# Causal attention on two cores a batch: from an interleaved token split masked on TensorE to 128-token blocks masked by contraction rows and GpSimd

## What was changed

Tokens are dealt to the partners in alternating blocks of 128, where they alternated one by one. In a pair of diagonal tiles the own tile is then a plain triangle, and the partner's is either wholly hidden or wholly allowed. The transposed scores lose their mask matmul. The partner's tile is hidden by 8 more contraction rows, one for each pair (98 rows become 106): -2^100 in the keys that are hidden, 1 in the queries of that pair; they are loaded from constants and stay. The own triangle is cut out of the exponentials by an affine_select on GpSimd, over 4 heads x 128 columns, 4 in a unit, 32 in all. The planner knows the new steps. The mask on the row maxima remains a matmul.

```diff
+FAR = -(2.0 ** 100)
+PAIRS = S // (PARTNERS * P)
...
-Q_ROWS = 3 * DH + ONES_ROWS
+MAX_ROWS = 3 * DH + ONES_ROWS
+
+Q_ROWS = MAX_ROWS + PAIRS
...
+def triangular(g, t):
+    return not off_diagonal(g, t) and t % PARTNERS == 0
...
             out += [("st", hg, g, t, h) for h in range(HG)]
+            out += [("cut", hg, g, t)] if triangular(g, t) else []
             out += [("add", hg, g, t) for some in sum_groups(g) if t in some[1:]]
...
+    def wait_probs(eng, hg, g, t):
+
+        if triangular(g, t):
+            eng.wait_ge(cut_done, nth["cut", hg, g, t])
+        else:
+            eng.wait_ge(exp_done, nth["st", hg, g, t, HG - 1])
+
+    def cut(pool, zero, hg, g, t):
+        c0 = first_query(g, t)
+        pool.wait_ge(exp_done, nth["st", hg, g, t, HG - 1])
+        block = probs[:, tile_at[hg, g, t] % PROB_SLOTS, :, c0:c0 + P]
+        pool.affine_select(block, block, [[0, HG], [1, P]], ALU.is_ge, zero, base=0, channel_multiplier=-1)\
+            .then_inc(cut_done, 1)
...
+    def load_pairs(sp, a):
+
+        for tile, source, n_tok in ((k_sb[a], pairs["k"], S), (q_sb[a], pairs["q"], OWN)):
+            sp.dma_start(tile[MAX_ROWS:Q_ROWS, :, :].bitcast(F32),
+                         source.unsqueeze(1).broadcast_to([PAIRS, HG, n_tok])).then_inc(pairs_in[a], 16)
...
-        c0, diagonal = first_query(g, t), not off_diagonal(g, t)
+        c0 = first_query(g, t)
         out = ps[:, ST_BANKS[n % len(ST_BANKS)], :]
         mm = pe.matmul(out[:, c0:GTOK], k_sb[a][:, h, P * t:P * t + P], q_sb[a][:, h, GTOK * g + c0:GTOK * g + GTOK],
-                       start=True, stop=not diagonal)
-        if diagonal:
-            partner = t % PARTNERS
-            mm = pe.matmul(out[:, c0:c0 + P], ident_bf[:, :], masks_bf[:, 1, P * partner:P * partner + P],
-                           start=False, stop=True)
+                       start=True, stop=True)
         mm.then_inc(st_done, 1)
...
-        pe.wait_ge(exp_done, nth["st", hg, g, t, HG - 1])
+        wait_probs(pe, hg, g, t)
         c0 = first_query(g, t)
         for h in range(HG):
             lane = slice(DH * h, DH * h + DH)
...
-            pe = self.hold("pe", ready, width / 2370.0 + (0 if off_diagonal(g, t) else 0.06))
+            pe = self.hold("pe", ready, width / 2370.0)
...
+        elif kind == "cut":
+            hg, g, t = x[1:]
+            done = self.hold("pool", self.at("st", hg, g, t, HG - 1), 0.1 + HG * P / 456.0)
...
-    tokens = np.arange(S).reshape(S // (PARTNERS * P), P, PARTNERS).swapaxes(1, 2)
+    tokens = np.arange(S).reshape(PAIRS, PARTNERS, P)
     return np.roll(tokens, -part, axis=1).reshape(S)
```

More of the change, by code:

```diff
@@ L160, in first_steps, with norms_and_projections @@
     return out
-def norms_and_projections(nc, sem, small, ps, w, x_in_all, x_mid, q_t, k_t, v_all):
+def norms_and_projections(nc, sem, small, ps, w, x_in_all, x_mid, pairs, q_t, k_t, v_all):
     steps = first_steps()
@@ L190, in norms_and_projections @@
         rope = sb("rope", [P, 2, GT, 2, 2, DH])
-        masks32 = sb("masks32", [P, 2, PARTNERS * P])
+        masks32 = sb("masks32", [P, PARTNERS * P])
         qkv = sb("qkv", [P, GT, 3 * D])
@@ L214, in norms_and_projections @@
         rope_in = [sem("rope_in0"), sem("rope_in1")]
+        pairs_kept = sem("pairs_kept")
         rope_mul, rope_done = sem("rope_mul"), sem("rope_done")
@@ L275, in sync_part @@
             sp.dma_start(bias[:, :], w["b_qkv"].partition_broadcast(P)).then_inc(bias_in, 16)
-            sp.dma_start(masks32[:, :, :], w["masks"]).then_inc(masks_in, 16)
+            sp.dma_start(masks32[:, :], w["masks"]).then_inc(masks_in, 16)
             load_rope(0, 0)
             load_rope(1, 1)
+            for n in pairs:
+                sp.dma_start(pairs[n], w[n + "_pairs"]).then_inc(pairs_kept, 16)
             def store_qk(g, some):
@@ L476, in masks @@
                 act.copy(ident_bf[:, :], ident[:, :]).then_inc(masks_set, 1)
-                act.copy(masks_bf[:, :, :], masks32[:, :, :]).then_inc(masks_set, 1)
+                act.copy(masks_bf[:, :], masks32[:, :]).then_inc(masks_set, 1)
             def norm(g, n):
@@ L671, in projected, with pairs_stored @@
             eng.wait_ge(q_free, Q_BANKS + KG * len(q_uses))
+        def pairs_stored(eng):
+            eng.wait_ge(pairs_kept, 2 * 16)
         def banks_free(eng):
@@ L690, in norms_and_projections @@
                 "values_stored": values_stored, "heads_stored": heads_stored, "masks_ready": masks_ready,
-                "banks_free": banks_free, "stored": stored}
+                "banks_free": banks_free, "stored": stored, "pairs_stored": pairs_stored}
 M_BANKS, ST_BANKS = (0, 1, 2), (3, 4, 5)
@@ L808, in tensor_time, with attention @@
     return whole * (GTOK - first_query(*step[2:4])) / GTOK if whole else 0.0
-def attention(nc, sem, steps, before, consts, ps, w, q_t, k_t, v_all, yt_all, memory):
+def attention(nc, sem, steps, before, consts, ps, w, pairs, q_t, k_t, v_all, yt_all, memory):
     count, nth = {}, {}
@@ L843, in attention @@
     chunk_max, neg_max, neg_parts = (consts[n] for n in ("chunk_max", "neg_max", "neg_parts"))
-    ones_set = sem("ones_set")
+    ones_set, pairs_in = sem("ones_set"), [sem("pairs_in0"), sem("pairs_in1")]
     qk_in = [[sem("qk_in%d_%d" % (a, g)) for g in range(QG)] for a in range(2)]
@@ L851, in attention @@
     adds_done = {engine: sem("adds_done_" + engine) for engine in ("gpsimd", "vector")}
-    tile_used = sem("tile_used")
+    tile_used, cut_done = sem("tile_used"), sem("cut_done")
     y_taken, inverted = sem("y_taken"), sem("inverted")
@@ L905, in load_first_operands @@
     def load_first_operands(sp):
+        before["pairs_stored"](sp)
         before["normalised"](sp)
@@ L909, in load_first_operands @@
         load_qk(sp, 0, 0)
+        load_pairs(sp, 0)
     def sync_part(sp, load_last_weights):
@@ L919, in sync_part @@
         load_last_weights(sp)
+        load_pairs(sp, 1)
         for g in range(QG):
@@ L944, in gpsimd_start @@
             keys = slice(g * S // QG, (g + 1) * S // QG)
-            pool.memset(k_sb[0][3 * DH:Q_ROWS, :, keys].bitcast(F32), 1.0).then_inc(ones_set, 1)
+            pool.memset(k_sb[0][3 * DH:MAX_ROWS, :, keys].bitcast(F32), 1.0).then_inc(ones_set, 1)
         before["projected"](pool)
         pool.wait_ge(ones_set, 1 + QG)
-        pool.memset(k_sb[1][3 * DH:Q_ROWS, :, :].bitcast(F32), 1.0).then_inc(ones_set, 1)
+        pool.memset(k_sb[1][3 * DH:MAX_ROWS, :, :].bitcast(F32), 1.0).then_inc(ones_set, 1)
         pool.wait_ge(ones_set, 2 + QG)
@@ L963, in add @@
                 eng.wait_ge(sums_used, n - SUM_SLOTS + 1)
+            wait_probs(eng, hg, g, t - 1)
             source = probs[:, tile_at[hg, g, t - 1] % PROB_SLOTS, :, c0:]
@@ L967, in add @@
             source = out
-        eng.wait_ge(exp_done, nth["st", hg, g, t, HG - 1])
+        wait_probs(eng, hg, g, t)
         eng.tensor_tensor(out, source, probs[:, tile_at[x] % PROB_SLOTS, :, c0:], ALU.add)\
@@ L1000, in chunk @@
         if diagonal:
-            mm = pe.matmul(bank[:, width - PARTNERS * P:width], ident_bf[:, :], masks_bf[:, 0, :],
+            mm = pe.matmul(bank[:, width - PARTNERS * P:width], ident_bf[:, :], masks_bf[:, :],
                            start=False, stop=True)
@@ L1020, in scores_t @@
             pe.wait_ge(ones_set, ROWS_SET[hg, g])
+            pe.wait_ge(pairs_in[hg % 2], 2 * 16)
         if t == 0:
@@ L1085, in scalar_step @@
             act.wait_ge(scored, n + 1)
-            act.copy(q_sb[hg % 2][3 * DH:Q_ROWS, h, GTOK * g:GTOK * g + GTOK],
+            act.copy(q_sb[hg % 2][3 * DH:MAX_ROWS, h, GTOK * g:GTOK * g + GTOK],
                      ps[0:ONES_ROWS, M_BANKS[n % len(M_BANKS)], :]).then_inc(rows_taken, 1)
@@ L1149, in attention @@
     return {"sync": sync_part, "load_first_operands": load_first_operands, "gpsimd_start": gpsimd_start,
-            "add": add, "divide": divide, "tensor_step": tensor_step,
+            "add": add, "cut": cut, "divide": divide, "tensor_step": tensor_step,
             "scalar_step": scalar_step,
@@ L1254, in ready @@
             hg, g, t = x[1:]
-            ready = self.at("st", hg, g, t, HG - 1)
+            ready = max(self.at("st", hg, g, t, HG - 1), self.at("cut", hg, g, t))
             if t == 0:
@@ L1262, in ready @@
         if kind == "den":
-            return 0.0
+            return self.at("cut", *x[1:])
         if kind in FINAL_TENSOR_TIME:
@@ L1318, in take @@
             done = self.st_banks[n] = self.hold("act", max(pe, self.slots[self.slot_of[x[1:4]]]), 0.05 + width / 1200.0)
+        elif kind == "cut":
+            hg, g, t = x[1:]
+            done = self.hold("pool", self.at("st", hg, g, t, HG - 1), 0.1 + HG * P / 456.0)
+            slot = self.slot_of[hg, g, t]
+            self.slots[slot] = max(self.slots[slot], done)
         elif kind == "add":
@@ L1325, in take @@
                 self.done["slot", hg, g, some[0]] = self.group_slot
```

(23 more changed lines are left out.)

## The computation

```python
def attn(x, Wqkv, bqkv, Wproj, bproj):          # H = 16 heads, DH = 32
    qkv = (x @ Wqkv.T + bqkv).reshape(b, t, H, 3 * DH).transpose(0, 2, 1, 3)
    q, k, v = jnp.split(qkv, 3, axis=-1)
    q = q * rope + _rotate(q) * (1.0 - rope)
    k = k * rope + _rotate(k) * (1.0 - rope)
    att = jnp.einsum('bhtd,bhsd->bhts', q, k) * (1.0 / math.sqrt(DH))
    att = jnp.where(jnp.tril(jnp.ones((t, t), dtype=bool)), att, -jnp.inf)
    y = jnp.einsum('bhts,bhsd->bhtd', jax.nn.softmax(att, axis=-1), v)
    return y.transpose(0, 2, 1, 3).reshape(b, t, d) @ Wproj.T + bproj

x = x + 0.5 * ffn(layernorm(x))
x = x + attn(layernorm(x), Wqkv, bqkv, Wproj, bproj)
x = x + 0.5 * ffn(layernorm(x))
```

## Where the time went without the edit

| | |
|---|---|
| time, median of 3 runs | 732.7 us (730.57 to 733.33) |
| span of the profiled execution, slowest core | 731.9 us (cores 713.7 to 731.9) |
| busy: PE, DVE, ACT, POOL | 620.9, 473.3, 295.8, 261.5 us |
| 330 to 680 us (five stretches of 70): PE busy | 66.4, 62.0, 62.9, 62.3, 64.5 us |
| the same: POOL busy | 36.5, 42.4, 27.5, 37.7, 13.2 us |
| the same: granted PE clock, share of full | 0.81, 0.93, 0.98, 0.95, 1.00 |
| chain of waits: PE in all, L1028, L1032 | 62%, 9%, 2% of the span |

### Its profile

One profiled execution on the slowest core, in us unless ns is written; L12 is line 12 of the kernel. 1 busy time (PEld: TensorE's weight loads), 2 busy tenths in 40 slices (PEclk: granted clock), 3 DMA queues, 4 the chain that ended last, 5 costly groups with the idle time before them and its releaser, 6 DMA issues.

```text
span 731.9 us, 9456 instructions; the slowest of 8 cores (713.7 to 731.9 us)
## 1 busy us (share of the span) xinstructions
PE 620.9 (85%) x3600; PEld 370.9 (51%) x3600; DVE 473.3 (65%) x864; ACT 295.8 (40%) x621; POOL 261.5 (36%) x117
## 2 busy tenths in 40 slices
PE   2679898988869839998999889998978988999685
PEld 1336666677658514544445444454433544465453
DVE  4866976564535727798567576776777582955662
ACT  2443243120200204254545355454634365545654
POOL 0342410615246502128741347515366355500000
PEclk9979999999988657877789999999999999999799
DMA  8711353352591899500002940019500042000002
GB/s 212 229 46 41 91 155 115 99 175 57 168 187 52 187 208 191 116 1 14 1 1 47 203 97 1 0 21 206 121 0 1 1 131 86 1 1 1 0 30 86
DMA packets 55772, 61.89 MB, mean 85 GB/s; under 512 B 4144, under 2 KB 39216, under 8 KB 55728
## 3 DMA queue, kind: packets, MB, share of 16 engines
q1 hardware_dynamic: 55728, 61.30, 33.7%
HBM read 38.74 MB, written 22.54 MB: 84 GB/s over the span
## 4 chain that ended last, share of the span: by engine, by line
PE 62%; DVE 15%; DMA 10%; ACT 7%; SPq 3%; issue 2%; POOL 1%; ACTq 0%; POOLq 0%; DVEq 0%
PE ps L437 12%; PE ps L998 10%; PE ps L1028 9%; PE ps L1049 8%; DMA s_q<-q_t 6%; PE ps L1065 4%; DVE s_neg_parts L1139 4%; DVE s_chunk_max L1121 3%; PE ps L1576 3%; SPq L896 3%; PE ps L1010 2%; PE ps L1032 2%; PE ps L425 2%; DVE s_y_den L1147 2%; DMA f_x_sb<-in_x 2%
## 5 line engine op out<-in xcount | busy, mean ns | idle before, releaser
L1121 DVE TENSOR_REDUCE s_chunk_max<-ps 128x1 f32<-128x512 f32 (+1 forms) x320 | 193.5, 638 | 105.4 <-PE ps L998 64.6
L1103 ACT ACTIVATE s_probs<-ps 128x512 f32<-128x512 f32 (+3 forms) x384 | 168.6, 494 | 178.4 <-PE ps L1032 117.5
L998 PE MATMUL ps<-s_k,s_q 96*128 96x512 f32 (+1 forms) x320 | 139.6, 481 | 43.2 <-DVE s_chunk_max L1121 21.6
L1028 PE MATMUL ps<-s_q,s_k 98*128 98x512 f32 (+3 forms) x384 | 140.7, 416 | 4.8 <-ACT s_probs L1103 4.4
L437 PE MATMUL ps<-f_w_mm,f_xt 128*128 128x512 f32 x480 | 120.7, 406 | 3.5 <-DVE f_xt L584 3.5
L998 PEld LDWEIGHTS ps<-s_k,s_q 96*128 96x128 f32 x320 | 66.0, 217 | 102.2 <-DVE s_chunk_max L1121 52.1
L969 POOL TENSOR_TENSOR s_sums<-s_probs 128x2048 f32<-128x2048 f32 (+1 forms) x20 | 83.3, 4170 | 77.3 <-ACT s_probs L1103 77.3
L352 POOL TENSOR_TENSOR f_products<-f_qkv,f_rope 128x512 f32<-128x512 f32 x48 | 60.5, 1290 | 127.3 <-DVE f_qkv L614 124.1
L437 PEld LDWEIGHTS ps<-f_w_mm,f_xt 128*128 128x128 f32 x480 | 91.9, 195 | 25.0 <-DVE f_xt L584 5.1
L1028 PEld LDWEIGHTS ps<-s_q,s_k 98*128 98x128 f32 x384 | 78.5, 210 | 38.2 <-ACT s_probs L1103 20.3
L1049 PE MATMUL ps<-s_probs,s_v 128*32 128x512 f32 (+3 forms) x768 | 88.6, 535 | 2.7 <-ACT s_probs L1103 2.7
(11 more groups left out here) (102 smaller groups left out, 729.7 us busy)
## 6 DMA issues: line engine op xcount, KB each, us to landing
s_k<-k_t SPq DMA_DIRECT2D x24, 512.0 KB, 13.3
k_t<-f_qk_parts SPq DMA_DIRECT2D x32, 256.0 KB, 3.5
s_q<-q_t SPq DMA_DIRECT2D x24, 256.0 KB, 15.4
q_t<-f_qk_parts SPq DMA_DIRECT2D x16, 256.0 KB, 3.4
v_all<-f_qkv SPq DMA_DIRECT2D x4, 1024.0 KB, 5.8
s_v<-v_all SPq DMA_DIRECT2D x8, 512.0 KB, 15.9
f_x_sb<-in_x SPq DMA_DIRECT2D x3, 1024.0 KB, 7.4
f_qkv<-in_w_qkv SPq DMA_DIRECT2D x4, 768.0 KB, 13.4
```

The source lines that it names most:

```text
L998: mm = pe.matmul(bank[:, 0:width], q_sb[a][0:3 * DH, h, row:row + P], k_sb[a][0:3 * DH, h, GTOK * c:GTOK * c + width], start=True, stop=no ...
L1028: mm = pe.matmul(out[:, c0:GTOK], k_sb[a][:, h, P * t:P * t + P], q_sb[a][:, h, GTOK * g + c0:GTOK * g + GTOK], start=True, stop=not diagonal)
L1103: act.activation(probs[:, tile % PROB_SLOTS, h, c0:GTOK], ps[:, ST_BANKS[n % len(ST_BANKS)], c0:GTOK], ACT.Exp)\
L1121: dve.tensor_reduce(chunk_max[:, row_slot[hg, g, h], r, c:c + 1], ps[:, M_BANKS[n % len(M_BANKS)], 0:chunk_width(g, r, c)], AX_X, ALU.max)\
```

## On the chip

The edit cost 1.2% of the run time.

The changed kernel takes 741.7 us (median of 4 runs, 739.69 to 745.92) against 733.0 us before (median of 4): 1.0115 of the time, 95% interval 1.007 to 1.016. It is slower. Some executions show the cores of one die at a lower granted clock and a longer time; the ratios here leave these out, and one kernel further down has a single time left and so no ratio.

The account below looks back on a forecast made before the run. TensorE was taken to set the pace, with 62% of the span by the chain of waits. From 732.7 us, less 23 for the masks, plus 10 for the selections' delays, came about 720 us, range 706 to 737.

Parts of the forecast that it names:

- The delays of the selections: On GpSimd, between exponentials and their product with the values: 0 to 2 us per tile, mostly filled, charged 0.3 us each.
- The masks: On TensorE, 256 identity matmuls adding the mask to transposed scores: removal saves 0.09 us each (0.05 to 0.14), 23 us.
- the chain of waits: Over the whole span, it gives TensorE 62%, and the line of the mask matmuls 2%, 14.6 us.
- The selections: On GpSimd, 32 selections of 128x512 elements, about 41 us of its idle time, charged 10 us in all.
- the place that I had named: Third tile of short units: its selection stuck on GpSimd behind division and addition, two additions running 8 us on end.
- The other side: Selections behind GpSimd's division and additions stall TensorE over 32 us, masks worth only 15 us: about 750 us; slower 0.22.

Follow-up runs that it names:

- one kernel further down: The changed kernel with a planner that counts the selections' GpSimd time and the lower score price, but not the wait for selections: a single time, 726.0 us.

## Looking back

### Why the prediction was wrong

The forecast was 720 us: 732.7 less 23 us for 256 masks off TensorE, plus 10 us for waits on 32 selections. The kernel took 741.7 us. The steps measured one by one come to some 13 us off for the masks, 5 us on for the selections (with the eight extra contraction rows), and 17 us on for the new order of instructions: 733 - 13 + 5 + 17, about 742.

- **The main cause is the order of instructions, and the step that failed is that the sum had no term for it.** The diff also changes the planner, which lays down ahead of time what each engine does in which sequence; the prediction took that order as given. With the selections in its clock the planner believes that GpSimd is 5 us behind at the first diagonal tile of the first long unit (16 key tiles), where the trace shows 1.5 us. There and in the two long units after it, it puts 12 or 13 row-maximum chunks (score matmuls whose only use is a maximum that VectorE reduces) ahead of that tile's product with the values, where 3 or 4 stood. With the old order kept, the same change took 0.9885 of the time before; in its own order it took 1.0115. The old kernel, masks and all, took 1.0312 in the new order. Gathering 12 chunks at that one place of each of the three units in the old order took the changed kernel from 0.9885 to 1.0049, and a planner that counts the wait for a selection in the short units (8 key tiles) alone gave 0.9956. So the cluster is some 1.6% of the 2.3%, 12 of 17 us, give or take 0.6%; what the rest of the order costs is not told apart.
- **The delays of the selections were to be "most of them filled by the next scores and by row-maximum chunks"; the new order fills them at a loss.** The chunks are no filler beyond a few: each needs a reduction on VectorE (0.68 us for one alone), there are three banks for them, and 12 reductions took 7.07 us on end. In that time ScalarE had no scores for 6.6 us, and the product that the chunks were to bridge started 6.6 us after its selection was done. TensorE, held to the pace of those reductions, came down from a granted clock of 1.00 to 0.50, the lower of its two levels (1.2 GHz), and eight matmuls took 1.94 us where they take 1.07. The Trainium skill (TensorE: Matmul & The Clock Gate, Part 1) says that an activity monitor sets the clock by how busy the array has lately been, between these two levels. The trace shows the fall, with 1.00, 0.86 and 0.50 in three stretches of 5 us, but its records have TensorE busy 4.43 and 4.70 us of the first two, so they do not show what the monitor counts. How much of the 12 us is the lower clock and how much the wait on VectorE no run tells apart: over 250 to 700 us the clock was 0.86 to 0.88 on the eight cores of the changed kernel, and 0.87 to 0.92 with the same work in the old order.
- **The masks: right in kind, over-sized in the old order.** I took 0.09 us each, between 0.05 and 0.14 us. Leaving out the masks alone in the old order saved 13 us, 0.051 us each (0.027 to 0.075), the low end, and close to the 14.6 us that the chain of waits gave to their line. In the new order, without selections, leaving them out saved 22 us, 0.086 us each; the intervals do not settle whether the two differ. In the changed kernel one score matmul of 128 columns follows the last by about 0.125 us, against 0.19 us with a mask.
- **The selections: about the right size.** I charged 10 us. In the old order the kernel with selections took 0.9885 and the one with neither masks nor selections 0.9822: 0.6% or 4.6 us, with intervals that leave anything up to 1.6%. In the new order leaving them out saved 1.0%, 7.5 us. Of the three waits of the slowest core two are at the place that I had named, the third tile of a short unit, and one is at the fifth tile of the last short unit. In the first of them the selection started 5 us after its exponentials, behind the division and an addition, and TensorE waited 3.05 us.
- **The other side was named with the wrong reason.** I had put down 750 us, should the selections stall TensorE for 1 us and more at each of 32 tiles. On the slowest core TensorE waited for them in three places, 9.9 us in all. In the old order the change took 0.9885, about 724.6 us, inside the range and 5 us from the forecast. That nearness is in part luck, as two terms err against each other: the masks were worth 10 us less than I had put down, and the selections seem to have cost 5 us less.

### What to carry to other kernels

Where a planner orders the engines' work from a table of costs, a new step in that table is a second change, and it can outweigh the first: run the new work in the old order and the old work in the new order, before either is judged. A stream that another engine drains is filler only as deep as its buffers, here three banks; a longer run of it goes at the other engine's rate, here 12 reductions in 7.07 us, and keeps the streams behind it waiting. A planner that is wrong about which engine is late does harm just where it means to help, so its clock is worth holding against a trace at the places where it bunches work.

### What I had not expected of the hardware

A selection on GpSimd, one input of 128x512 in float32, took 0.634 us, a product of two inputs of that size 1.27 us. The Trainium skill (GPSIMD Engine Reference, 4.1 Engine selection) calls elementwise work with two inputs about twice as slow on GpSimd as on VectorE, and work with one input roughly at line rate. These rows agree for two inputs (1.288 us for a product of 128x512 on GpSimd, 0.687 us for an operation with two inputs of that size on VectorE, one of them in PSUM), and the selection takes half of the product; no run has the selection on VectorE.

TensorE's clock fell while its records showed it busy for 4.70 of 5 us. Nine chunk matmuls of 512 columns took 4.7 us there, at the pace of VectorE's reductions, where three of them in a row take 0.75 us elsewhere in the same trace (at 388.65 us): the busy time of these records does not tell how full the array is. The fall does not come each time: with the cluster alone in the old order, four of the eight cores kept 1.00 in the first long unit. And how chunks lie between scores seems to matter beyond their number: with the cluster dealt out in bunches of some four behind the scores, the kernel took 1.0294 of the time before.
